# An attention and FFN block on one core: values of two steps in three pieces, the rounding of h on GpSimd, a new order in the last group

### What is the reference?

```
xn = layernorm(x)                                  # x: (4, 1024, 128), float32
q, k, v = split(xn @ W_qkv.T + b_qkv)              # 16 heads of 8
att = einsum('bthd,bshd->bhts', q, k) / sqrt(8)
att_v = einsum('bhts,bshd->bthd', softmax(att), v)
a = att_v @ W_out.T + b_out

def fp4(x):   # blocks of 16 along the last axis
    scale = max(max(abs(block)) / 6, 1e-12)
    return nearest of (0, .5, 1, 1.5, 2, 3, 4, 6) to abs(block / scale), * sign * scale

h = silu(fp4(xn) @ fp4(w_gate).T) * (fp4(xn) @ fp4(w_up).T)   # 352 columns
out = x + a + fp4(h) @ fp4(w_down).T
```

### What was edited?

- The values are weighed in units of two steps, two steps behind the scores: three pieces of 344, 336 and 336 columns (the middle one in two parts), behind the third, the sixth and the eighth pair of maxima and scores.
- GpSimd does the rounding of h, one group's two tiles at a time, in clamped parts of three binades; VectorE keeps the block maxima and one reciprocal per group.
- The FFN jobs stand behind steps 3, 7, 11 and 15 instead of 4 to 7.
- From step 4 of the last group on, scores, whole values and units of the projection come in a new order, with a fourth bank for scores; batches 0 and 1 are loaded for the projection in earlier groups, and the results have a place each.

```diff
-PROJ_STEPS = (7, 8, 10, 11, 12, 13, 15)
+LATE = STEPS - LEAD
+PIECES = (((0, 0, 344),), ((0, 344, 512), (1, 0, 176)), ((1, 176, 512),))
+LATE_ORDER = (1, 0, 3, 2)
+UNITS = {5: 1, 6: 1, 7: 1, 8: 2, 9: 2, 10: 1, 11: 1, 12: 1, 13: 1, 14: 1, 15: 1}
...
-HB = CT * FF // BLOCK
-WSTEPS, XSTEPS, HSTEPS = 4, 9, 7
-FIRST_JOB, JOBS = 4, 4
-ENTRIES = STEPS * HG + JOBS
+HB = 2 * FF // BLOCK
+RSTEPS = 9
+WSTEPS, XSTEPS = 4, 9
+JOB_STEPS = (3, 7, 11, 15)
+ENTRIES = STEPS * HG + len(JOB_STEPS)
...
-        out_ready, out_done = sem("out_ready"), [sem(f"out_done{half}") for half in range(2)]
+        out_ready, out_done = sem("out_ready"), sem("out_done")
+        def ring(G, e):
+            at = e - entry(LATE + 1, 0)
+            if G < GROUPS - 1 or at < 0:
+                return bank[e % 3]
+            if at % 4 == 3:
+                return mxbank[1][:, 512:1024]
+            return bank[(entry(LATE + 1, 0) + at % 4) % 3]
+        def order(G, s):
+            return LATE_ORDER if G == GROUPS - 1 and s >= LATE else ORDER
...
-            def scale_h(c):
...
-            def round_h(c):
...
-            def restore_h(c):
...
+            def within(dst, bound):
+                return nc.gpsimd.tensor_scalar(dst, h_a, bound, -bound, ALU.min, ALU.max)
+            def shifted(t, by):
+                return nc.gpsimd.tensor_scalar(t, t, 1.0, by, ALU.mult, ALU.add)
+            def scales_h(u):
+                am, sc = (amax_h[:, i, scales_of(u)] for i in range(2))
+                pool.wait_ge(h_amax, u + 1)
+                nc.gpsimd.tensor_scalar(sc, am, 1.0 / 6.0, 1e-12, ALU.mult, ALU.max).then_inc(h_scales, 1)
+            def split_h(u):
+                at = u * RSTEPS
+                r0, rs = (amax_h[:, i, scales_of(u)] for i in range(2, 4))
+                pool.wait_ge(h_inverse, u + 1)
+                nc.gpsimd.tensor_scalar(rs, r0, 1.0 - 2.0 ** -23, None, ALU.mult).then_inc(h_step, 1)
+                pool.wait_ge(h_step, at + 1)
+                times_scale(nc.gpsimd, h_a, h_tiles(u), rs, HB).then_inc(h_step, 1)
+                pool.wait_ge(h_step, at + 2)
+                within(h_2, 2.0)
+                within(h_4, 4.0).then_inc(h_step, 1)
+                pool.wait_ge(h_step, at + 3)
+                nc.gpsimd.tensor_tensor(h_a, h_a, h_4, ALU.subtract).then_inc(h_step, 1)
+                pool.wait_ge(h_step, at + 4)
+                nc.gpsimd.tensor_tensor(h_4, h_4, h_2, ALU.subtract).then_inc(h_step, 1)
+            def round_h(u):
+                at = u * RSTEPS
+                half, one, two = (1.5 * 2.0 ** n for n in (22, 23, 24))
+                pool.wait_ge(h_step, at + 5)
+                shifted(h_2, half)
+                shifted(h_a, two)
+                shifted(h_4, one).then_inc(h_step, 1)
+                pool.wait_ge(h_step, at + 6)
+                shifted(h_2, -half)
+                shifted(h_a, -two)
+                shifted(h_4, -one).then_inc(h_step, 1)
+                pool.wait_ge(h_step, at + 7)
+                nc.gpsimd.tensor_tensor(h_2, h_2, h_4, ALU.add).then_inc(h_step, 1)
+                pool.wait_ge(h_step, at + 8)
+                nc.gpsimd.tensor_tensor(h_2, h_2, h_a, ALU.add).then_inc(h_step, 1)
+            def restore_h(u):
+                pool.wait_ge(h_step, (u + 1) * RSTEPS)
+                k = u % 2 * 2
+                times_scale(nc.gpsimd, hq[:, k:k + 2, :].rearrange("p n f -> p (n f)"), h_2, amax_h[:, 1, scales_of(u)],
...
             def group(G, par, last):
...
                     group_values(G + 1, 1 - par)
+                if G > 0:
+                    add_ffn(G - 1)
                 max_parts(G, 1)
+                if not last:
+                    round_h(G + 1)
+                    restore_h(G + 1)
                 add_bias(G)
-                if G % 2 == 0 and G < GROUPS - 2:
-                    scale_h(G // 2 + 1)
-                if G % 2 == 1 and not last:
-                    round_h(G // 2 + 1)
-                add_ffn(G)
+                if G + 2 < GROUPS:
+                    scales_h(G + 2)
                 if not last:
                     max_parts(G + 1, 0)
-                if G % 2 == 1 and not last:
-                    restore_h(G // 2 + 1)
-            scale_h(0)
+                if G + 2 < GROUPS:
+                    split_h(G + 2)
+            for u in range(2):
+                scales_h(u)
+            split_h(0)
             pool.wait_ge(vg_zero, 1)
...
             max_parts(0, 0)
+            split_h(1)
             for G in range(GROUPS):
                 group(G, G % 2, G == GROUPS - 1)
+            add_ffn(GROUPS - 1)
         @block.vector
...
-            def h_steps(c):
...
-            def amax_part(c, n):
...
-            def scale_and_inverse(c):
...
-            def shrink_inverse(c):
...
-            def binades_part(c, n):
...
-            def offset_part(c, n):
...
-            def rounding_share(G, i):
...
+            def h_maxima(u):
+                wait(dve, hq_ready, u - 1)
+                nc.vector.tensor_reduce(amax_h[:, 0, scales_of(u)], blocks(h_tiles(u)), AX_X, ALU.max,
+                                        apply_absolute_value=True).then_inc(h_amax, 1)
+            def h_inverses(u):
+                dve.wait_ge(h_scales, u + 1)
+                nc.vector.reciprocal(amax_h[:, 2, scales_of(u)], amax_h[:, 1, scales_of(u)]).then_inc(h_inverse, 1)
...
                 if not last:
-                    for i in range(4):
-                        maxima(G + 1, 0, 2 * i, 2 * i + 1)
-                        if G < GROUPS - 2:
-                            rounding_share(G, i)
-                        maxima(G + 1, 0, 2 * i + 1, 2 * i + 2)
-                    maxima(G + 1, 0, 8, 16)
+                    maxima(G + 1, 0, 0, 3)
+                    if G + 2 < GROUPS:
+                        h_maxima(G + 2)
+                    maxima(G + 1, 0, 3, 13)
+                    if G + 2 < GROUPS:
+                        h_inverses(G + 2)
+                    maxima(G + 1, 0, 13, 16)
                     if not first:
...
                     maxima(G + 1, 1, 0, 2 * (LEAD - BT))
-            maxima(0, 0, 0, 4)
-            for i in range(4):
-                rounding_share(-1, i)
-            maxima(0, 0, 4, 16)
+            for u in range(2):
+                h_inverses(u)
+            maxima(0, 0, 0, 16)
             turn_maxima(0, 0)
...
                         wait(act, pv_done, G * STEPS + s - PSLOTS + 1)
-                    nc.scalar.activation(probs[:, slot(G, s), ORDER[j], :], bank[e % 3][:, :], ACT.Exp,
+                    nc.scalar.activation(probs[:, slot(G, s), order(G, s)[j], :], ring(G, e)[:, :], ACT.Exp,
                                          scale=SCALE).then_inc(probs_ready, 1)
             def ffn_job(G, par, s):
-                e, n = entry(s, HG), s - FIRST_JOB
+                e, n = entry(s, HG), JOB_STEPS.index(s)
                 act.wait_ge(score_psum, G * ENTRIES + (e + 1))
                 if n % 2 == 0:
-                    nc.scalar.activation(hqT, bank[e % 3][:, 0:3 * P], ACT.Copy).then_inc(probs_ready, 1)
+                    nc.scalar.activation(hqT, ring(G, e)[:, 0:3 * P], ACT.Copy).then_inc(probs_ready, 1)
                 else:
-                    nc.scalar.activation(ffn[:, 2 * par + n // 2, :], bank[e % 3][:, 0:P],
+                    nc.scalar.activation(ffn[:, 2 * par + n // 2, :], ring(G, e)[:, 0:P],
                                          ACT.Copy).then_inc(probs_ready, 1)
...
-                wait(pe, probs_ready, G * ENTRIES + (e - (1, 1, 4)[e] if e < 3 else e - 2))
+                at = e - entry(LATE + 1, 0)
+                if G == GROUPS - 1 and at == 3:
+                    pe.wait_ge(max_read, GROUPS * 32)
+                elif G == GROUPS - 1 and at > 3:
+                    pe.wait_ge(probs_ready, G * ENTRIES + e - 3)
+                else:
+                    wait(pe, probs_ready, G * ENTRIES + (e - (1, 1, 4)[e] if e < 3 else e - 2))
             def scores(G, par, s, js):
...
                     pe.wait_ge(probs_ready, G * ENTRIES + (entry(s, HG - 1) + 1))
-                cols = slice(part * 256, (part + 1) * 256)
+                cols = slice(lo, hi)
                 for k in range(HG):
                     m = nc.tensor.matmul(obank[32 * k:32 * k + 32, cols], v_g[:, par, st, k, :],
-                                         probs[:, slot(G, s), k, cols], start=(st == 0 and part == 0),
+                                         probs[:, slot(G, s), k, cols], start=(st == 0 and lo == 0),
                                          stop=(st == BT - 1), skip_group_check=True)
-                if part == 1:
+                if hi == 512:
                     m.then_inc(pv_done, 1)
...
-            def group(G, par, first, last, chunks):
...
+            def project_units(s):
+                done = sum(UNITS[t] for t in UNITS if t < s)
+                for u in range(done, done + UNITS[s]):
+                    project(u // 2, (u % 2 * 2, u % 2 * 2 + 1))
```

(160 more changed lines are left out.)

9 lines of the change are left out of this document (removed).

### What does the profiler show before the change?

One profiled execution on the slowest core, in us unless ns is written; L12 is line 12 of the kernel. 1 busy time (PEld: TensorE's weight loads), 2 busy tenths in 40 slices (PEclk: granted clock), 3 DMA queues, 4 the chain that ended last, 5 costly groups with the idle time before them and its releaser, 6 DMA issues.

```text
span 807.3 us, 17008 instructions
## 1 busy us (share of the span) xinstructions
PE 744.5 (92%) x6815; PEld 244.2 (30%) x6815; DVE 739.8 (92%) x862; ACT 650.6 (81%) x1254; POOL 170.5 (21%) x227
## 2 busy tenths in 40 slices
PE   2688868999999999999999999999999999999996
PEld 1355531222222222222222222222222223232343
DVE  7898989999999999999999999999999999999453
ACT  2576730799999999999899989998999899989862
POOL 4200014021512151215121512151215121510100
PEclk9699985799999999999999999999999999999997
DMA  5145430202020202020202020202020202020451
GB/s 150 46 137 192 162 129 6 38 15 56 18 56 17 55 18 57 17 56 17 56 17 56 18 55 18 56 17 57 17 57 19 55 19 54 28 46 17 122 144 53
DMA packets 53039, 44.87 MB, mean 56 GB/s; under 512 B 20048, under 2 KB 41824, under 8 KB 52960
## 3 DMA queue, kind: packets, MB, share of 16 engines
q1 hardware_dynamic: 52960, 43.78, 22.1%
HBM read 20.14 MB, written 23.58 MB: 54 GB/s over the span
## 4 chain that ended last, share of the span: by engine, by line
DVE 57%; PE 36%; SPq 2%; issue 2%; DMA 2%; ACT 1%; ACTq 0%
DVE mx L683 47%; PE obank L1057 13%; PE mxbank L993 12%; PE bank L1022 3%; PE bank L1040 3%; DVE amax_h L608 2%; SPq L277 2%; PE mxbank L1085 1%; DMA stacks_dram<-qk_p 1%; PE bank L1037 1%; PE mxbank L959 1%; PE mxbank L961 1%; DVE stats L492 1%; DVE amax_h L617 1%; DVE late L581 1%
## 5 line engine op out<-in xcount | busy, mean ns | idle before, releaser
L871 ACT ACTIVATE probs<-bank 128x512 f32<-128x512 f32 x1024 | 552.3, 599 | 70.0 <-PE bank L1022 57.1
L683 DVE TENSOR_REDUCE mx<-mxbank 128x1 f32<-128x1024 f32 x512 | 591.0, 1211 | 16.4 <-PE mxbank L993 16.4
L993 PE MATMUL mxbank<-kst,qst 48*128 48x512 bf16 x1024 | 319.1, 393 | 21.1 <-DVE mx L683 18.2
L1057 PE MATMUL obank<-probs,v_g 128*32 128x256 f32 x4096 | 321.0, 391 | 0.0
L1022 PE MATMUL bank<-qst,kst 51*128 51x512 bf16 x1024 | 317.1, 384 | 0.7 <-ACT probs L871 0.7
L1057 PEld LDWEIGHTS obank<-probs,v_g 128*32 128x32 f32 x4096 | 84.2, 108 | 195.9 <-issue 117.3
L993 PEld LDWEIGHTS mxbank<-kst,qst 48*128 48x128 bf16 x1024 | 57.2, 94 | 235.0 <-DVE mx L683 178.0
L1022 PEld LDWEIGHTS bank<-qst,kst 51*128 51x128 bf16 x1024 | 60.2, 94 | 27.0 <-ACT probs L871 25.4
L451 POOL TENSOR_TENSOR mrow<-mxT,zero 128x32 bf16<-128x32 f32 x32 | 8.1, 252 | 245.3 <-DVE mxT L691 245.3
L221 POOL TENSOR_TENSOR late<-h_all,amax_h 128x1408 f32<-128x1408 f32 x8 | 20.7, 2588 | 143.6 <-DVE amax_h L622 143.6
L415 POOL TENSOR_TENSOR late<-late 128x1408 f32<-128x1408 f32 x8 | 25.4, 3170 | 60.0 <-DVE late L228 60.0
(11 more groups left out here) (106 smaller groups left out, 439.7 us busy)
## 6 DMA issues: line engine op xcount, KB each, us to landing
stacks_dram<-qk_p SPq DMA_DIRECT2D x96, 128.0 KB
o_dram<-o_e SPq DMA_DIRECT2D x30, 256.0 KB, 2.1
qst<-stacks_dram SPq DMA_DIRECT2D x32, 192.0 KB, 3.9
kst<-stacks_dram SPq DMA_DIRECT2D x32, 192.0 KB, 4.6
x_all<-in_x SPq DMA_DIRECT2D x4, 512.0 KB, 5.4
out_y<-h_all SPq DMA_DIRECT2D x8, 256.0 KB, 3.4
rowmax_dram<-mrow SPq DMA_DIRECT2D x96, 8.0 KB
late<-o_dram SPq DMA_DIRECT2D x3, 512.0 KB, 4.9
```

What stands on the lines that cost most here:

```text
L683: nc.vector.tensor_reduce(mx[:, half, col:col + 1], mxbank[n % 2][:, :], AX_X, ALU.max).then_inc(max_read, 1)
L871: nc.scalar.activation(probs[:, slot(G, s), ORDER[j], :], bank[e % 3][:, :], ACT.Exp, scale=SCALE).then_inc(probs_ready, 1)
L993: m = nc.tensor.matmul(mxbank[n % 2][:, s * 512:(s + 1) * 512], qst[64 * p:64 * p + KROWS, par, half, i, t * P:(t + 1) * P], kst[64 * p:64 ...
L1057: m = nc.tensor.matmul(obank[32 * k:32 * k + 32, cols], v_g[:, par, st, k, :], probs[:, slot(G, s), k, cols], start=(st == 0 and part == 0 ...
```

### How long did it take before?

| what | before |
|---|---|
| median of 3 runs (lowest to highest) | 809.69 us (808.08 to 809.86) |
| profiled execution, its own time / its span | 809.05 / 807.3 us |
| busy in the span: TensorE / VectorE / ScalarE / GpSimd | 744.5 / 739.8 / 650.6 / 170.5 us |
| busy from 440 to 520 us: the same four | 78.10 / 78.11 / 73.11 / 19.45 us |
| busy from 760 to 807 us: the same four | 40.14 / 17.61 / 23.63 / 0.73 us |
| granted TensorE clock, 200 to 760 us | 1.00 of full speed |
| chain of waits that ended last | VectorE 57%, TensorE 36% |
| one and the same maximum, two groups apart, in that chain | at 455.41 and at 535.46 us |

### What was expected?

VectorE was taken to bound the kernel, with little room on TensorE. From 809.7 us, some 4 us more over 15 groups and 8 less in the last group gave about 806 us, range 789 to 820.

### Faster or slower?

New time over old: 1.0241, so slower.

The changed kernel took 828.63 us (median of 4 runs, 828.3 to 829.32) against 809.53 us for the kernel before: 1.0241 times as long, 95% interval 1.0223 to 1.0258. It is 2.4% slower. Two of the seven runs of the kernel before that stand beside the first four experiments, and one run of the experiment with halves one step behind, were slow ones, and the ratios leave them out.

A forecast was written before the change was run, and what follows sets the result against it.

The forecast's parts named there:

- VectorE standing about 0.4 us in every two steps: Row maxima: refilling a bank around the first piece takes 1.45 to 1.5 us, the other read covers 1.05; 3.2 a group.
- the cut that the forecast looked at: First piece of the values, 344 columns, about 0.75 us, between third and fourth pair, in the middle of one row maximum.
- the sum of a group, 40.3 us: One group: 32 x 1.13, plus 3.2 of standing, plus 0.9 for the maxima of h; 40.3 against 40.0 before.
- the stand: VectorE idle at the row maxima, about 0.4 us in every two steps, 3.2 a group; reciprocals and transposes fall into it.
- The forecast's way to the other side: Strongest slower case: stand of 0.6 us, ring slot waiting for spread jobs, 1.2 us a group more; 822 us; slower 0.37.
- the 785 us for no stand: Faster case for the whole kernel: VectorE's stand at the row maxima hardly arises, giving 785 us.
- The relief of VectorE: Binades and offsets of h and some small operations leave VectorE, about 1.2 us a group.
- The last group came as forecast: Last group: 2.7 instead of 3.5 us a step, over ten to twelve steps 8 us less.
- GpSimd was read rightly: Before group 0: GpSimd's longer chain should stay hidden behind the first maxima; no size given.

The follow-up runs named there:

- the first four experiments: Changed kernel with third product behind first piece, 822.23 us; halves one step behind, 867.58; first piece of 176 columns, 819.12; kernel before with the three pieces alone, 835.91.

### Why was the prediction wrong?

Forecast were 806 us, with a range of 789 to 820, and more likely faster than slower; measured were 828.6, 2.4% slower.

**The main cause of the measured outcome is that the values of two steps are weighed in three pieces instead of four halves.** With four halves put back and all else of the change kept, the kernel took 800.7 us, 27.9 less; with the three pieces, two steps behind the scores, alone put into the kernel before, it took 835.9, 25.9 more than that kernel beside it. TensorE saves one turn in four, about 0.25 us in two steps, and VectorE pays 0.49 for it: it reads the row maxima through two banks, and with three pieces the fillings come unevenly. One piece stands inside a maximum, so from the release of its bank to its reading go 1.51 us, of which the other bank covers 1.05. Two steps take 5.01 us for four maxima of 1.13. GpSimd's rounding, the spread jobs and the distance of two steps are all in the kernel of 800.7 us, and the first two of them are not in that of 835.9.

**The mechanism was foreseen, its size was not.** The forecast had VectorE standing about 0.4 us in every two steps, from 1.45 to 1.5 us less 1.05. Measured were 5.01 - 4.52 = 0.49: 3.9 us a group instead of 3.2, 0.7 too little. With the third of each eight products for the row maxima moved behind the piece, so that no maximum was cut, the kernel came down only to 822.2, by 6.4 of the 27.9 us: the cut that the forecast looked at is only a part of what three pieces cost.

**The step that failed is the sum of a group, 40.3 us, which had nothing for the FFN jobs and 0.7 us too little for the stand.** Measured were 41.82: 0.7 more for the stand, 0.95 for the jobs, 0.1 less for the maxima of h. I let VectorE's stand take up the reciprocals and transposes, rightly, and let the jobs, as no longer crowded, cost nothing. But in two steps with a job the chain runs through a piece, the job and the next piece, 5.10 us with the short one (0.48) and 5.50 or, where the maxima of h had just delayed VectorE, 5.29 with the long one (0.86). Eight times 5.01, 0.79 for the maxima of h, and 0.09 + 0.49 + 0.09 + 0.28 for the four jobs make 41.82. With two of the three matmuls of each job left out, a group took 40.87 and the kernel 811.9 us: the jobs cost 0.95 us a group, 14 us in all. The forecast's way to the other side, a stand of 0.6 us and 1.2 us a group for the jobs, at 822 us, named both terms, but counted them as the less likely case. Its sum doesn't come out: 8 x 0.2 and 1.2 are 2.8 us a group, 42 us in all, and so about 848. Nor do the 785 us for no stand: 3.2 us a group less than forecast are 48 us, about 758, before the reciprocals and transposes that the stand had taken up come back.

**The relief of VectorE came to nothing.** About 1.2 us a group of rounding left it, as forecast. With four halves, where no piece stands inside a maximum, a group still takes 40.03 us, as before: VectorE now stands 0.58 and 0.41 us behind the long jobs, and in all its idle time before the maxima is 6.2 us in 160, where it was 3.6. In the kernel before, the four jobs of a group (from 437.12 to 446.46 in the chain) lay beside VectorE's operations of rounding, and it stood 0.28 us once, behind the last job:

```profile
445.10 0.52 DVE L228 TENSOR_SCALAR late<-late 128x704 f32<-128x704 f32 x1
445.53 1.22 DVE L683 TENSOR_REDUCE mx<-mxbank 128x1 f32<-128x1024 f32 x1
447.03 4.62 DVE L683 TENSOR_REDUCE mx<-mxbank 128x1 f32<-128x1024 f32 x4 [0.28 <-PE mxbank L993]
```

That the relief was lost because jobs and rounding no longer lie side by side is read from these timelines; no run moved the jobs back by themselves. That the kernel with four halves is 8.2 us faster than the one before, run beside it (800.7 and 808.95), comes in the main from the last group, 46.3 us from its step 4 on instead of 52.9.

**The last group came as forecast.** Forecast were 8 us less; from its step 4 to the end it took 46.0 us instead of 52.9, 6.9 less.

**GpSimd was read rightly.** Its chain did not hold up group 0: from the first of the row maxima to the thirty-third went 41.0 us, before 41.5. Its work, 79 instead of 39 us in 160, did not slow VectorE: a maximum took 1216 ns against 1211, and the maxima of h, read from SBUF, 876 against 875.

### What carries over to other kernels?

Where one engine feeds another through two buffers, look at the distance of the fillings, not at their number: a saving of turns that puts a long piece of other work between two halves of one filling is paid by the reader, here with 0.49 us in every two steps against 0.25 saved. Moving the piece out from between the halves isn't enough by itself: it gave back 6.4 of 27.9 us. Work out the chain from the release of a buffer to its next reading for each position of the pattern, with all that stands in the queue there, odd jobs too.

Where two engines have extra work at the same time, the one's work may hide the other's: whoever moves one half elsewhere, as here the rounding off VectorE and the jobs out of its steps, has to look for what the other half then waits for. Here the group stayed at 40.03 us with 1.2 us of work taken off one engine.

### What did the runs show of the hardware?

- A wait of 1.62 us of TensorE was followed by some 4 us of slower products. In the kernel with halves one step behind, the granted clock was 0.72 of full speed in the mean from 455 to 461 us, 0.50 from 457.5 to 460.5 (1.2 instead of 2.4 GHz), and 1.00 from 445 to 454 and from 461 to 470; the first products after the wait took 0.60 us instead of 0.39. Not every such wait did this: of 28 of 1.57 or 1.62 us, once in eight steps, 16 were followed by products of 0.6 us and 12 were not. They are in the kernel of 867.6 us, and not in the one with halves two steps behind, which took 800.7. In the changed kernel TensorE waits 1.21 us once a group, and the granted clock stays at 1.00 from 200 to 760 us. The Trainium skill says in "TensorE: Matmul & The Clock Gate", part 1, that "the default state is throttled, and activity releases the throttle"; the trace agrees for the wait shown, with 0.60 us behind the idle time and 0.39 again from 461.28 on.
- A turn to the values and back has a fixed cost: in the kernel before, 256 columns held up the next product by 0.57 us and 512 by 1.00, so 0.43 for 256 columns and 0.14 for the turn, with another 0.10 from the pairs to the values (0.31 us from the last product of a row maximum to them, where two such products follow each other by 0.21). The Trainium skill, "TensorEngine Tiling (Array Packing)", key properties, has it that a change of the tiling mode drains the engine. The products here use 48 or 51 rows and the values 32 columns, and the 0.14 us agree in kind, if the drain is what they are; no run here separates the drain from the rest.
- On GpSimd an operation with one input and two constants took 777 ns for 704 float32 columns, one with two inputs 1682.
